# Destination one-hots of the edge sum made by ScalarE, and deeper loads in the gates

### What is the reference?

```python
# first layer
e = relu(ea @ ee_w1 + ee_b1) @ ee_w2 + ee_b2
msg = x[src] + e
agg = segment_sum(msg, dst, num_segments=n)
h = (1.0 + eps) * x + agg
...
# second layer, behind the two weighted sums over edges (a_in, a_out)
a = concatenate((a_in, a_out), axis=1)
xi = a @ W_x2i + b_x2i
hh = h @ W_h2h
i_i, i_n = split(xi, 2, axis=1)
h_i, h_n = split(hh, 2, axis=1)
input_gate = sigmoid(i_i + h_i)
new_gate = tanh(i_n + h_n)
h = new_gate + input_gate * (h - new_gate)
# and x = layernorm(x + h)
```

### What does the change do?

In the edge sum a one-hot row was a comparison of the numbers 0 to 127 with the destination's place. ScalarE now makes it in two steps: the distance |place - n| for each tile (ten activations with a bias per partition), and max(0, 1 - distance) for ten tiles in one activation. Ten distances are spread over four pairs; the complement follows in the fourth. VectorE loses the comparison and the copy of the places. In the gates the SBUF buffers of the loads are seven deep instead of three; the turned blocks in PSUM stay three deep.

```diff
@@ -414,6 +414,8 @@
         b1_row = n.sb("b1_row", [P, 3])
         b1_rows = n.sb("b1_rows", [P, C], BF16)
         hot = n.sb("hot", [P, 2, THIRD, P], F32R)
+        gaps = n.sb("gaps", [P, THIRD, P])
+        one = n.sb("one", [P, 1])
         terms = n.sb("terms", [P, RING, 2, 2, 2, C])
         sort = n.sb("sort", [P, SORT_W], BF16)
         oh = n.sb("oh", [P, BUCKETS, CT], BF16)
@@ -436,8 +438,7 @@
         ps = n.ps("ps", [P, 2 * C])
         ps_put = n.ps("ps_put", [P, 512])
         put_sort = ps_put[:, 0:SORT_W]
-        put_near = ps_put[:, SORT_W:SORT_W + 2 * THIRD].rearrange("p (k t) -> p k t", k=2)
-        put_rank = ps_put[:, SORT_W + 2 * THIRD:SORT_W + 2 * THIRD + CT]
+        put_rank = ps_put[:, SORT_W:SORT_W + CT]
         ps_rank = n.ps("ps_rank", [P, 512])
         ps_m = ps_rank
         ps_rec = n.ps("ps_rec", [P, 512])
@@ -447,7 +448,7 @@
         attr_loaded = [n.sem(f"attr_loaded{u}") for u in range(2)]
         gathered = [n.sem(f"gathered{u}") for u in range(RING)]
         hot_stored = [n.sem(f"hot_stored{u}") for u in range(2)]
-        sort_put, near_put = n.sem("sort_put"), n.sem("near_put")
+        sort_put, gaps_ready = n.sem("sort_put"), n.sem("gaps_ready")
         sort_loaded, records_stored = n.sem("sort_loaded"), n.sem("records_stored")
         ones_set, earlier_set = n.sem("ones_set"), n.sem("earlier_set")
         turns, turns_v, turns_sp = n.sem("turns"), n.sem("turns_v"), n.sem("turns_sp")
@@ -652,6 +653,26 @@
                 nc.scalar.activation(terms[:, u % RING, :, 1, 0, :].bitcast(F32R), ps_h[:, u % 2, :, 0:C], ACT.Relu
                                      ).then_inc(high_ready, 1)
 
+
+            def distances(i, q, tiles):
+                third = i * 6 + q
+                if 0 in tiles and (not isinstance(third, int) or third):
+                    act.wait_ge(hot_ready, third)
+                for t_ in tiles:
+                    ins = nc.scalar.activation(gaps[:, t_, :], iota[:], ACT.Abs, scale=-1.0,
+                                               bias=near[:, bass.ds(third * THIRD + t_, 1)])
+                if THIRD - 1 in tiles:
+                    ins.then_inc(gaps_ready, 1)
+
+            def one_hots(i, q):
+                third = i * 6 + q
+                if not isinstance(third, int) or third >= 2:
+                    act.wait_ge(summed, (third - 1) * RING)
+                    act.wait_ge(hot_stored[q % 2], (i * 3 + q // 2) * 16)
+                act.wait_ge(gaps_ready, third + 1)
+                nc.scalar.activation(hot[:, q % 2], gaps[:], ACT.Relu, scale=-1.0, bias=one[:, 0:1]
+                                     ).then_inc(hot_ready, 1)
+
             def turn_hots(c):
                 act.wait_ge(oh_ready, c + 1)
                 act.wait_ge(sort_used, c + 1)
@@ -685,7 +706,15 @@
                     if v == PAIRS - 1:
                         copy_records(c)
                     relu(i, u)
-
+                    q, at = u // RING + 1, u % RING
+                    if at < 4:
+                        distances(i, q, range(at * 3 - at // 3, min(at * 3 + 3 - at // 2, THIRD)))
+                    if at == 3:
+                        one_hots(i, q)
+
+            act.wait_ge(ones_set, 1)
+            distances(0, 0, range(THIRD))
+            one_hots(0, 0)
             bodies_of(act, body)
             for u in range(2):
                 relu(bodies, u)
@@ -697,6 +726,7 @@
             v.sem_inc(rec_added, 1)
             v.sem_inc(moved_added, 1)
             v.sem_inc(sort_used, 1)
+            v.memset(one[:], 1.0)
             v.memset(again[:], 1.0).then_inc(turns_v, 1)
             v.memset(rec_at[:], 0)
             v.memset(ones_b[:], 1.0)
@@ -728,17 +758,6 @@
                                        in1=terms[:, u % RING, :, 1, 0, :], op0=ALU.max, op1=ALU.subtract
                                        ).then_inc(low_ready, 1)
 
-            def one_hots(i, q):
-                third = i * 6 + q
-                if not isinstance(third, int) or third >= 2:
-                    v.wait_ge(summed, (third - 1) * RING)
-                    v.wait_ge(hot_stored[q % 2], (i * 3 + q // 2) * 16)
-                v.tensor_copy(put_near[:, q % 2], near[:, bass.ds(third * THIRD, THIRD)]).then_inc(near_put, 1)
-                v.wait_ge(near_put, third + 1)
-                v.tensor_tensor(hot[:, q % 2], iota[:].unsqueeze(1).to_broadcast([P, THIRD, P]),
-                                put_near[:, q % 2].unsqueeze(2).to_broadcast([P, THIRD, P]),
-                                ALU.is_equal).then_inc(hot_ready, 1)
-
             def bucket_hots(c):
                 v.wait_ge(sort_loaded, c * 16 + 16)
                 v.tensor_copy(put_sort, sort[:]).then_inc(sort_put, 1)
@@ -809,8 +828,6 @@
                     k, step = u // PAIRS, u % PAIRS
                     c = i * 2 + k
                     low_parts(i, u + 1)
-                    if u % RING == RING - 2:
-                        one_hots(i, u // RING + 1)
                     if step == 0:
                         bucket_hots(c)
                     elif step == 1:
@@ -828,7 +845,6 @@
                     elif step == PAIRS - 1:
                         add_weights(c)
 
-            one_hots(0, 0)
             low_parts(0, 0)
             bodies_of(v, body)
             low_parts(bodies, 1)
@@ -1849,7 +1865,7 @@
 
     acc, ident = t["acc"], t["ident"]
     KC = 2 * CC
-    LOADS = 3
+    LOADS, TURNS = SEED, 3
     with ExitStack() as s:
         n = Names(nc, "gates", s)
         w_x = n.sb("w_x", [P, KC, 2 * C])
@@ -1863,7 +1879,7 @@
         stats = n.sb("stats", [P, 6])
         mv, std, rstd = n.sb("mv", [P, NB, 2]), n.sb("std", [P, NB]), n.sb("rstd", [P, NB])
         eps = n.sb("eps", [P, 1])
-        ps_t = n.ps("ps_t", [P, LOADS, 2, C])
+        ps_t = n.ps("ps_t", [P, TURNS, 2, C])
         ps_g = n.ps("ps_g", [P, 2, 2 * C])
         weights, eps_set = n.sem("weights"), n.sem("eps_set")
         loaded = [n.sem(f"loaded{k}") for k in range(LOADS)]
@@ -1901,12 +1917,12 @@
         def _(pe):
             def turn(b):
                 pe.wait_ge(loaded[b % LOADS], (b // LOADS) * 32 + 32)
-                if b >= LOADS:
-                    pe.wait_ge(mixed, b - LOADS + 1)
+                if b >= TURNS:
+                    pe.wait_ge(mixed, b - TURNS + 1)
                 for c in range(CC):
-                    nc.tensor.transpose(ps_t[:, b % LOADS, 0, c * P:(c + 1) * P], acc[:, b, c * P:(c + 1) * P], ident[:])
+                    nc.tensor.transpose(ps_t[:, b % TURNS, 0, c * P:(c + 1) * P], acc[:, b, c * P:(c + 1) * P], ident[:])
                 for c in range(CC):
-                    mm = nc.tensor.transpose(ps_t[:, b % LOADS, 1, c * P:(c + 1) * P], h_t[:, b % LOADS, c, :], ident[:])
+                    mm = nc.tensor.transpose(ps_t[:, b % TURNS, 1, c * P:(c + 1) * P], h_t[:, b % LOADS, c, :], ident[:])
                 mm.then_inc(turned, 1)
 
             turn(0)
@@ -1935,7 +1951,7 @@
                 act.wait_ge(turned, b + 1)
                 if b >= 2:
                     act.wait_ge(multiplied, b - 1)
-                nc.scalar.activation(sums_t[:, b % 2].rearrange("p c n -> p (c n)"), ps_t[:, b % LOADS, 0, :], ACT.Copy
+                nc.scalar.activation(sums_t[:, b % 2].rearrange("p c n -> p (c n)"), ps_t[:, b % TURNS, 0, :], ACT.Copy
                                      ).then_inc(sums_ready, 1)
 
             def root(q):
@@ -1973,7 +1989,7 @@
             def mix(b):
                 v.wait_ge(gates_ready, b + 1)
                 new, y = gate[:, b % 2, C:2 * C], acc[:, b, 0:C]
-                then(v.tensor_tensor(y, ps_t[:, b % LOADS, 1, :], new, ALU.subtract))
+                then(v.tensor_tensor(y, ps_t[:, b % TURNS, 1, :], new, ALU.subtract))
                 then(v.tensor_tensor(y, y, gate[:, b % 2, 0:C], ALU.mult))
                 then(v.tensor_tensor(y, y, new, ALU.add))
                 then(v.tensor_tensor(y, y, x1[:, b % LOADS, :], ALU.add))
```

### What did one profiled run look like?

How to read it: one execution, slowest core, us unless ns; L and a number is a source line. 1 busy time by engine, 2 the same in 40 slices (tenths; PEclk the granted TensorE clock), 3 DMA queues, 4 the chain that set the end, 5 groups by cost and what they waited for, 6 DMA issues and landing times. The chain is left out here.

```text
span 7176.1 us, 107674 instructions
## 1 busy us (share of the span) xinstructions
PE 5909.5 (82%) x27431; PEld 3549.7 (49%) x27431; DVE 4908.5 (68%) x9899; ACT 2271.5 (32%) x4792; POOL 3446.2 (48%) x3259
## 2 busy tenths in 40 slices
PE   0888888888888788888887699999999999996665
PEld 0444444444444344445444366666666666663222
DVE  6889889998899734444444678787877777762222
ACT  1322223222232222223322044444444444441111
POOL 2777777777777500000000077777777777750000
PEclk9999999999999999999999799999999999997777
DMA  5888888888888700000001466565656565651001
GB/s 169 252 255 256 250 257 257 257 258 256 250 257 258 232 26 4 4 5 4 4 5 44 157 184 183 173 185 173 186 172 186 177 183 170 182 152 51 30 30 33
DMA packets 625565, 1106.48 MB, mean 154 GB/s; under 512 B 129764, under 2 KB 403367, under 8 KB 624935
## 3 DMA queue, kind: packets, MB, share of 16 engines
q0 software_dynamic: 207360, 637.22, 30.2%
q1 hardware_dynamic: 364118, 352.52, 15.5%
q10 hardware_dynamic: 53712, 112.61, 5.0%
HBM read 942.97 MB, written 159.03 MB: 154 GB/s over the span
## 5 line engine op out<-in xcount | busy, mean ns | idle before, releaser
L1510 POOL DMA_INDIRECT sum_rows<-feat_in,sum_index x1620 | 1750.6, 1081 | 2185.8 <-DMA sum_index<-in_src 1632.9
L544 POOL DMA_INDIRECT sum_terms<-x_plus_b,sum_index x1620 | 1666.5, 1029 | 643.2 <-issue 443.8
L1537 PE MATMUL sum_ps_out<-sum_part,sum_near 128*128 128x512 f32 (+1 forms) x2808 | 1266.4, 574 | 42.9 <-ACT sum_part L1618 30.7
L582 PE MATMUL sum_ps<-sum_terms,sum_hot 128*128 128x512 f32 x3240 | 999.8, 431 | 288.0 <-DMA sum_terms<-x_plus_b,sum_index 222.0
L1660 DVE SCALAR_TENSOR_TENSOR sum_rows<-sum_rows,sum_iw,sum_high 128x256 fp32r<-128x256 f32 x1620 | 672.8, 480 | 450.9 <-ACT sum_high L1610 449.7
L1610 ACT ACTIVATE sum_high<-sum_rows,sum_iw 128x256 fp32r<-128x256 f32 x1620 | 681.8, 496 | 857.9 <-DMA sum_rows<-feat_in,sum_index 824.1
L652 ACT ACTIVATE sum_terms<-sum_ps_h 128x512 fp32r<-128x512 f32 x812 | 485.7, 598 | 1443.3 <-PE sum_ps_h L567 1441.5
L582 PEld LDWEIGHTS sum_ps<-sum_terms,sum_hot 128*128 128x128 f32 x3240 | 569.1, 193 | 604.8 <-issue 274.3
L1527 PEld LDWEIGHTS sum_ps_part<-sum_right,sum_left 128*128 128x128 f32 x5292 | 681.6, 194 | 258.8 <-issue 149.2
L1527 PE MATMUL sum_ps_part<-sum_right,sum_left 128*128 128x128 f32 x5292 | 725.9, 279 | 87.3 <-DVE sum_right L1673 86.6
L1673 DVE TENSOR_SCALAR sum_right<-iota,sum_record 128x128 f32<-128x128 f32 x2646 | 755.1, 364 | 0.0
(11 more groups left out here) (226 smaller groups left out, 6845.6 us busy)
## 6 DMA issues: line engine op xcount, KB each, us to landing
hot<-sum_hot SPq DMA_DIRECT2D x162, 640.0 KB
sum_hot<-hot ACTq DMA_DIRECT2D x324, 320.0 KB
sum_near<-feat_out SPq DMA_DIRECT2D x702, 128.0 KB, 2.8
sum_attr<-in_edge_attr SPq DMA_DIRECT2D x324, 160.0 KB, 4.8
sum_terms<-x_plus_b,sum_index POOLq DMA_INDIRECT x1620
sum_rows<-feat_in,sum_index POOLq DMA_INDIRECT x1620
acc<-in_x SPq DMA_DIRECT2D x1, 6272.0 KB, 27.3
x_plus_b<-prep_high SPq DMA_DIRECT2D x7, 896.0 KB, 4.4
```

The source lines that it names most:

```text
L544: pool.indirect_dma_start(out=terms[:, r, j, 0, :, :].rearrange("p h c -> p (h c)"), out_offset=None, in_=dram["x_plus_b2"], in_offset=bas ...
L582: mm = nc.tensor.matmul(ps[:], hot[:, (u // RING) % 2, 2 * (u % RING) + j, :], terms[:, r, j, :, half, :].bitcast(F32R), start=v + j + hal ...
L1510: pool.indirect_dma_start(out=rows[:, r, j, :], out_offset=None, in_=dram["feat_in"], in_offset=bass.IndirectOffsetOnAxis(ap=index[:, g // ...
L1537: mm = nc.tensor.matmul(ps_out[:, k, 0:size, :].rearrange("p j n -> p (j n)"), near[:, c % WIN, k * P:(k + 1) * P], part[:, c % 2, 0:size, ...
```

### How fast was the old version?

| What | Value |
|---|---|
| Time, median of 3 (lowest, highest) | 7180.24 us (7176.67, 7199.97) |
| Profiled execution, its time and its span | 7177.84 us, 7176.1 us |
| Busy over the span: TensorE, VectorE, ScalarE, GpSimd | 82%, 68%, 32%, 48% |
| Edge sum, 500 to 1500 us: VectorE, ScalarE, TensorE busy | 902.58, 293.80, 820.67 us |
| Edge sum, same stretch: granted clock, DMA share, GB/s | 0.98, 0.84, 256 |
| Gates, 6700 to 6900 us: TensorE busy, granted clock, DMA share | 123.28 us, 0.75, 0.09 |
| First load of the gates issued, end of the span | 6508.3 us, 7176.1 us |
| Gates, load of `h_t`: issue to landing, median | 2.2 us |
| ScalarE, an eviction of 128x128 in the second edge sum (mean) | 278 ns |

### What was predicted before the run?

GpSimd's gathers were taken to bound the edge sum, and a serial loop of load, TensorE and mix the gates. 7180 - 50 (edge sum) - 200 (gates, weighing the clock's chances) = 6930 us, range 6840 to 7040 us.

### Faster or slower?

The edit saved 2.6% of the run time.

With the change the kernel took 6998.85 us (median of 4; 6986.85 to 7006.39) against 7178.45 us of the kernel before: 180 us less, a ratio of 0.9744 with a 95% interval of 0.9718 to 0.9769. The profiled execution has a span of 6997.9 us.

A forecast was written before the change was run, and what follows sets the result against it.

The forecast's parts named there:

- the lower clock: Gates: the case where TensorE's upper clock does not stay and only the load's time goes, 49 x 2.56 = 125 us.
- This step: Gates: turning still waits for the mix three blocks back, so only the load's 2.56 us per block goes, 125 us.
- The step that failed: Gates: with the pause halved to about 2.5 us the upper clock stays, 8.7 us a block, 230 us; two chances in three.
- the two cases: Gates: 125 us saved if only the load's time goes, 230 us if TensorE's upper clock also stays.
- a third of their slack: Edge sum: gathers bound the stage 146 us below today; of VectorE's 267 us relief, about 50 us reaches the end.
- The strongest way to the other side: Edge sum: ScalarE's queue delays rectifications, 4 us per third exposed, 380 us added against 125 us, 7435 us; slower 0.03.

### Why was the prediction right in sum, and where it missed?

The prediction gave 6930 us with a range of 6840 to 7040 us; the kernel took 6998.85 us, inside the range, 180 us faster where 250 us had been the likeliest. The measured time lies next to what the prediction's own terms give for the lower clock, 7180 - 50 - 125 = 7005 us, but that closeness is luck: the edge sum brought some 30 to 40 us less than said, and the clock gave back 47 us that this case left out.

**The main cause: the loads of the gates.** The gates' loop was serial. VectorE mixes a block behind the next block's bias addition, the mix released the load of a buffer, and TensorE could not start before that load had landed. With seven buffers the load is there long before. Taking only this part of the change brought the kernel to 7019.24 us where the kernel before took 7193.15 us, a ratio of 0.9764 against the 0.9744 of both parts; with either, the gates shrank from 668 to 498 us. This step held: the loop stayed serial through the three buffers of turned blocks, and only the load's time went. Over the 46 blocks between the first and last ones, the mean time from the bias addition to TensorE's restart fell from 5.29 to 2.60 us, 46 x 2.69 = 124 us, where 125 us was said.

**The step that failed: TensorE's clock in the gates.** The prediction gave two chances in three that a pause of about 2.5 us would be short enough for the upper level (2.4 GHz), with a block at 8.7 us. The pause came out at 2.64 us, and 42 of the 46 blocks took 10.0 to 10.1 us: in most of them the transposes ran at the upper level, then the passes of 128x512 fell to 0.85 us apart, as before, and were back at 0.43 us apart only in the second half of the block. Four blocks stayed at the upper level throughout, after the same pause, and took 8.42 us. So the shorter pause gave back a part: in the mean the turning fell from 0.91 to 0.55 us, and the time from the first multiplication to the bias addition from 7.47 to 6.81 us, 1.02 us a block, 47 us. With the load's 124 us that makes the 170 us of the gates, between the 125 us and the 230 us of the two cases. With three spare multiplications in each pause, so that TensorE stood still for under 1 us, every pass stood 0.43 us apart, a block took 8.42 us, the gates 432 us and the kernel 6943.95 us. The Trainium skill's page "TensorE: Matmul & The Clock Gate", section "HAM oscillation — how this bites in real kernels", describes a kernel whose waits between short groups of matmuls bring the lower clock back for each group; these traces agree in 42 of 46 blocks, at a pause of 2.64 us.

**The edge sum: right reason, size too large.** The prediction said that gathers, not VectorE, bound this stage, and allowed a third of their slack, 50 us. It got 18 us in the profiled pair, 11 us in the mean of two traces with each edge sum, from 267 us taken off VectorE; another stage that the change doesn't touch differed by 9 us. The term that was mis-sized is the share of the slack that VectorE's relief could reach. GpSimd's own time is 2147 us of the stage's 2288 us, and 129 us of it are VectorE's doing: 54 gathers that meet VectorE's scan take 3.34 us in the mean instead of 0.95 us, and the change left the scan where it was. The 141 us on top are mostly waits that hang on rows landing: with rows of half the size and as many gathers the stage was 129 us shorter, and 15 us were left above GpSimd's own time. VectorE's comparisons were hardly in that chain: with no one-hots made by anyone the stage ended at 2473.9 us, no earlier than the 2463.5 us with the change. Nor is VectorE free: a second reduction of 2.7 us right behind the first in each chunk, 146 us in all, cost 54 us, with the gathers as short as before. Why that costs and the 267 us taken away brought so little stays open. Which of the transfers delays which isn't separated; the stores of the one-hots share the DMA engines with the gathers, and taking them away was not tried.

**ScalarE's in-order queue.** The strongest way to the other side was that ScalarE's new work would hold back the rectifications. It was mis-priced, 5.3 us per ten tiles (ten distances of 393 ns where 280 ns had been taken, a complement of 1.36 us where 1.1 us had been), and yet it cost nothing that shows: without that work the stage was no shorter, and VectorE's wait for rectifications was as long (380 us against 375 us). With rows of half the size in the gathers the wait fell to 268 us, though ScalarE had all of its work.

### What carries over to other kernels?

Before an engine is relieved, ask what an engine with no work there would change: the one-hots removed from everybody left the stage as long as it was, since GpSimd's own time for the gathers filled 94% of it. In a serial loop, take the load off the loop first, and count on TensorE's upper clock only where a trace shows it after a pause as long as the one that is left: 2.64 us was too long here in 42 of 46 blocks. Where two engines' waits follow from a third, the wait that the profile names (VectorE for ScalarE, 375 us) may be pure idle time passed on.

### What did the runs show of the hardware?

- With a pause of 2.64 us before each block of the gates, 42 of 46 blocks ran a part of their passes at the lower level of TensorE's clock (1.2 GHz), some 3.8 of 10.12 us in a typical one; four ran wholly at the upper level. The same loop with the pause cut to under 1 us by useless matmuls had a granted clock of 1.00, and the gates were 66 us shorter. In 28 of these 42 blocks the level fell a moment after the restart, not with it: the transposes came at the upper level, the turning in under 0.5 us, then passes 0.85 us apart. With the pause of 5.0 us and more of the kernel before, every turning took 0.90 us, the lower level.
- A gather that GpSimd issues while VectorE scans 1500 columns from two tiles in SBUF takes 2.8 to 4.0 us instead of 0.95 us. With one scan in a chunk there were 54 such gathers, with two scans 108; beside reductions of 2.7 us, which read one tile, there were none. The Trainium skill's page "SBUF — State Buffer", section "SBUF: two separate sides", says that VectorE and GpSimd share a pair of ports, and that an operation of VectorE with two inputs in SBUF can hold it alone for its whole length against a GpSimd operation that reads SBUF. The timelines agree: beside a scan of 3.27 us a gather took 3.52 us.
- ScalarE took 393 ns for 128x128 from SBUF with a bias per partition, and 278 ns for 128x128 from PSUM; 1280 columns took 1363 ns.
- The bytes of a gather didn't change GpSimd's time for it (1024 ns for rows of 1 KB and of 2 KB), only how long it waited later.
